# Layer 1's experts: gate and up weights side by side in DRAM, an expert in two transfers

### Which function is being tuned?

```
xs = jnp.repeat(x, K, axis=0)[sort_idx]
group_sizes = jnp.bincount(flat_idx, length=E).astype(jnp.int32)
gate = jax.lax.ragged_dot(xs, w_gate, group_sizes)
up = jax.lax.ragged_dot(xs, w_up, group_sizes)
down = jax.lax.ragged_dot(jax.nn.silu(gate) * up, w_down, group_sizes)
unsort = jnp.argsort(sort_idx)
routed = (down[unsort].reshape(T, K, H) * tkw[..., None]).sum(axis=1)
shared = jax.nn.silu(x @ sw_gate) * (x @ sw_up) @ sw_down
return (routed + shared).reshape(hidden_states.shape)
```

### Which lines change?

In DRAM the host lays gate and up of each expert side by side, 512 rows of 512 values in the place of two times 512 rows of 256. A partition takes four neighbouring rows, now one stretch of 8 KB, where it took four stretches of 1 KB from each of two tensors. The down weights (two neighbouring rows of 2 KB in a partition, 4 KB together) are written as one flat stretch. The semaphore counts go from three transfers to two. The layout in SBUF and the order of the work stay.

```diff
 def expert_weights(sp, I, W, e, s, sem):
 
-    for a, name in ((0, "wg1"), (1, "wu1")):
-        sp.dma_start(W["wgu"][:, s, :, a * F1:(a + 1) * F1], I[name][bass.ds(e, 1), :, :]
-                     .rearrange("o (p k) f -> p (o k) f", k=KH)).then_inc(sem, 16)
-    sp.dma_start(W["wd"][:, s, :, :], I["wd1"][bass.ds(e, 1), :, :]
-                 .rearrange("o (p c) n -> p (o c) n", c=F1 // P)).then_inc(sem, 16)
+    sp.dma_start(W["wgu"][:, s, :, :].rearrange("p k f -> p (k f)"), I["wgu1"][bass.ds(e, 1), :, :]
+                 .rearrange("o (p k) f -> p (o k f)", k=KH)).then_inc(sem, 16)
+    sp.dma_start(W["wd"][:, s, :, :].rearrange("p c n -> p (c n)"), I["wd1"][bass.ds(e, 1), :, :]
+                 .rearrange("o (p c) n -> p (o c n)", c=F1 // P)).then_inc(sem, 16)
...
-                    hold(sp, landed[s], 1 + 48 * (turn + (1 if s >= AHEAD else 0)), c["held"])
+                    hold(sp, landed[s], 1 + 32 * (turn + (1 if s >= AHEAD else 0)), c["held"])
...
-                    sp.wait_ge(sem["ahead"], 1 + 48 * AHEAD)
+                    sp.wait_ge(sem["ahead"], 1 + 32 * AHEAD)
...
-    i["wg1"], i["wu1"], i["wd1"] = (f(a["L1_ffn_" + n]) for n in ("w_gate", "w_up", "w_down"))
+    i["wgu1"] = f(np.concatenate([a["L1_ffn_w_gate"], a["L1_ffn_w_up"]], 2))
+    i["wd1"] = f(a["L1_ffn_w_down"])
```

### What does the profiler show before the change?

The page is one execution under the profiler, slowest core; times in us unless marked ns, Lnnn a source line. Parts: engine busy times, 40 slices in busy tenths (PEclk is TensorE's granted clock), DMA queues, the critical chain, the costliest instruction groups (busy, mean ns, idle before and its releaser), DMA issues. The chain is left out here.

```text
span 3239.0 us, 33981 instructions
## 1 busy us (share of the span) xinstructions
PE 2781.0 (86%) x9571; PEld 1266.8 (39%) x9572; DVE 1424.4 (44%) x2607; ACT 773.3 (24%) x1190; POOL 1104.0 (34%) x705
## 2 busy tenths in 40 slices
PE   5988975978999877689889988548999999999994
PEld 2343332433444333233333334213555555554552
DVE  7999998411001231376575645201333333332331
ACT  4756733200000010134333421000111111111110
POOL 2777665033000120154645323650222222222222
PEclk8999999989999998889999989779999999999997
DMA  3343232112100699730671004532666656766553
GB/s 124 111 107 107 68 71 80 71 44 71 53 0 26 233 349 327 193 100 1 172 197 54 1 27 175 201 154 83 153 148 144 135 114 137 192 147 146 105 92 55
DMA packets 280806, 385.98 MB, mean 119 GB/s; under 512 B 48514, under 2 KB 165059, under 8 KB 280706
## 3 DMA queue, kind: packets, MB, share of 16 engines
q1 hardware_dynamic: 212434, 243.23, 24.1%
q0 software_dynamic: 45376, 97.18, 14.8%
q10 hardware_dynamic: 22896, 44.30, 4.7%
HBM read 237.10 MB, written 160.27 MB: 123 GB/s over the span
## 5 line engine op out<-in xcount | busy, mean ns | idle before, releaser
L1975 PE MATMUL e_psg<-e_wgu,e_xsT 128*128 x1272 | 580.9, 600 | 3.7 <-SPq L1818 1.9
L1845 POOL DMA_INDIRECT out_x<-e_yo,e_dest x159 | 246.5, 1550 | 746.1 <-DMA out_x<-e_yo,e_dest 568.8
L285 POOL TENSOR_TENSOR hc<-hs,bcst 128x1024 f32<-128x1024 f32 x128 | 300.6, 2349 | 175.7 <-DVE ps_b L505 169.8
L1975 PEld LDWEIGHTS e_psg<-e_wgu,e_xsT 128*128 128x128 f32 x1272 | 229.9, 191 | 235.5 <-issue 235.0
L630 PE MATMUL ps_y<-hc,ident 128*128 128x512 f32 x512 | 242.6, 612 | 88.2 <-POOL hc L285 88.0
L1991 PE MATMUL e_pso<-e_wd,e_hT 128*128 x636 | 299.4, 593 | 4.1 <-DVE e_hT L1919 4.1
L511 DVE TENSOR_TENSOR_SCAN hs<-dA,ps_b 128x1024 f32<-128x1024 f32 x128 | 292.6, 2286 | 6.7 <-ACT dA L415 2.4
L1924 DVE TENSOR_TENSOR e_h<-e_psg,e_sg 128x256 f32<-128x256 f32 x159 | 67.4, 424 | 480.7 <-ACT e_sg L1864 480.7
L1223 PE MATMUL r_ps_t<-r_wd,r_h 128*128 128x512 f32 x480 | 214.2, 608 | 48.2 <-DVE r_h L972 24.7
L972 DVE TENSOR_TENSOR r_h<-r_ps_u,r_sg 128x512 f32<-128x512 f32 x60 | 41.3, 691 | 431.9 <-PE r_ps_u L1204 254.7
L1864 ACT ACTIVATE e_sg<-e_psg 128x256 f32<-128x256 f32 x159 | 60.9, 383 | 578.4 <-PE e_psg L1975 578.4
(11 more groups left out here) (414 smaller groups left out, 3714.6 us busy)
## 6 DMA issues: line engine op xcount, KB each, us to landing
e_xs<-slots_in ACTq DMA_DIRECT2D x159, 272.0 KB
slots_in<-zeros SPq DMA_DIRECT2D x160, 256.0 KB, 2.3
bcst<-bc_rows SPq DMA_DIRECT2D x128, 256.0 KB, 4.2
e_wgu<-in_wg SPq DMA_DIRECT2D x32, 512.0 KB
e_wgu<-in_wu SPq DMA_DIRECT2D x32, 512.0 KB
e_wd<-in_wd SPq DMA_DIRECT2D x32, 512.0 KB
e_w<-in_wg SPq DMA_DIRECT2D x11, 1408.0 KB
e_w<-in_wu SPq DMA_DIRECT2D x11, 1408.0 KB
```

What stands on the lines that cost most here:

```text
L285: pool.tensor_tensor(hc[:, it % 2, half(h), :], hs[:, it % 2, half(h), :], bc(bcst[:, q, 1, :], 1, HB), ALU.mult).then_inc(sem["hc"], 1)
L1845: pool.indirect_dma_start(out[:, :], bass.IndirectOffsetOnAxis(dest[:, q, 0:1], 0), yo[:, q, :], None, bounds_check=T + P - 1, oob_is_err= ...
L1975: j = pe.matmul(ps_g[:, q % 2, :], xsT[:, q % 2, k, :], wgu[:, bass.ds(e % RING, 1), k, :], start=k == 0, stop=k == KH - 1)
```

### What were the times without the change?

| what | us |
| --- | --- |
| median of three executions | 3258.51 |
| the profiled execution, its own time | 3240.78 |
| the profiled execution, its span | 3239.0 |
| gate and up products, first and last start | 2243.5, 3189.2 |
| GpSimd's adds, first and last start | 2257.4, 3229.7 |
| GpSimd idle before its adds: for the add before / for ScalarE's `e_yo` | 568.8 / 158.8 |
| one add, from issue to landing: least, median, most | 4.5, 4.8, 9.8 |
| TensorE idle before gate and up products, in all / for weights | 3.7 / 1.9 |
| SyncE waits at refills for TensorE's down products (28) | 661.3 |
| span 2243 to 3189: share of TensorE busy, granted clock | 0.97 to 1.00, 0.99 to 1.00 |

### What was predicted before the run?

The prediction took the chain of scatter-adds in layer 1's expert stage to bound the kernel, nearly in balance with TensorE. A 14 us gain and a 14 us loss cancel on the median of 3258.5 us: 3258 us, range 3220 to 3300 us.

### What happened to the run time?

New time over old: 1.0088, so slower.

| | before | after |
| --- | --- | --- |
| median of 24 executions each, us | 3243.7 | 3271.7 |
| ratio, with its 95% interval | | 1.0088 (1.0068 to 1.0109) |
| span of the profiled execution, us | 3239.0 | 3278.9 |
| gate and up products, last start | 3189.2 | 3228.1 |
| GpSimd's adds, first and last start | 2257.4, 3229.7 | 2257.9, 3269.6 |

A forecast was written before the change was run, and what follows sets the result against it.

The forecast's parts named there:

- What bounds the stage: Layer 1's expert stage: scatter-adds, each waiting for the one before to land, end the kernel; 5.82 us undisturbed, TensorE 5.87.
- the forecast's 63 us: Delay of the scatter-adds by traffic beside them, 967 us passed against 904 us, about 2.3 us for each of 28 refills.
- What earlier weights are worth: Expert stage: TensorE hardly waits for weights, 1.9 us in all, so earlier weights alone are worth nothing.
- The sum is about nil: Adds at 28 refills: 14 us gained by cheaper weight traffic, taken back by half a microsecond more for each refill.
- The mechanism named for the loss: An engine serves a begun 8 KB weight row longer before the add's 2 KB rows; half a microsecond more per refill.
- The strongest rival: Add waits for nearly the whole transfer: two microseconds more at 28 refills, 3315 us; slower by over 1%: chance 0.24.

### Why was the prediction wrong?

**What bounds the stage: right.** The forecast said that the adds, each waiting for the landing of the one before, are the path that ends the kernel, at 5.7 to 5.8 us undisturbed, and that traffic beside them is the delay on it. The traces bear that out: in 153 of the 159 adds of the kernel before, and 154 of the changed one, the tile had been ready for more than 5.9 us when its add started, and the changed kernel's stage is longer by what its adds are longer, 39.4 us over the 158 steps from one add's start to the next. With sixteen places for finished tiles in the changed kernel TensorE's last gate product started at 3190.5 us, 38 us sooner than without them, and the last add only at 3264.3. One reading in it was off by a tile: it counted 967 us, up to 3224.07, for 158 steps, and that is the time of 157. The last add started at 3229.7, and over 5.75 us for each of 158 steps 63.8 us were delay, so that the forecast's 63 us is still about right.

**What earlier weights are worth: right.** Nothing. An expert's weights cost a DMA engine 4.43 us and not 4.76, and TensorE waited for them 1.9 us in all before and 0.8 us after.

**"The sum is about nil": this is the step that failed.** It set a gain of 14 us for the adds (a tenth of the weights' traffic less) against a loss of 14 us (half a microsecond more for each of the 28 refills, the loads of a later expert's weights). No gain shows: the traffic did get 7% cheaper, but the adds got slower in sum. The loss was set too small. Count as excess what a step from add to add takes over 5.75 us: at the refills it rose from 62.6 to 80.8 us, 18.2 us or 0.65 us net for each refill. For the refills issued 1.0 to 2.4 us after an add's start it is 1.4 us with rows of 1 KB and 2.7 us with rows of 8 KB, over the traces of all kernels. The mechanism named for the loss was that a long row holds an engine while an add's rows wait. It fits what refills shortly after an add's start cost, and was weighed too light there. It says nothing of the moment, which counts too: 2.4 to 4.6 us after an add's start a refill costs 2.9 us with rows of 1 KB and 2.7 with rows of 8 KB, and later than that the long rows are the cheaper ones, 2.7 us beside 4.0. The changed kernel issued 16 of its 28 refills in that middle stretch, the kernel before 3. How much of the 18.2 us is the longer rows' own price and how much the shift of the moments stays open.

**A term was missing from the sum.** A slower add does not only delay the next. Once the adds are eight tiles behind, as many as there are places for finished tiles, VectorE waits for their count, ScalarE's load of the next tile goes out about 1 us after every add, and the two meet on the DMA engines: such an add took 6.49 us and not 5.75, with no weights near. The changed kernel had 23 such adds and 17.9 us in them, the kernel before 4 and 1.0 us. With sixteen places for finished tiles in the changed kernel the excess away from the refills fell from 22.4 to 10.3 us, and the ratio to the kernel before was 1.0054 (1.0029 to 1.0079), where it is 1.0088 (1.0068 to 1.0109) with eight. The two intervals overlap a little, so the size of this share, and not its presence in the trace, is what stays less certain. With the load moved behind the scaling of the tile before, no add had a load 1 us behind it, and the ratio was 1.0052 (1.0030 to 1.0074); but there TensorE waited for its tiles and set the pace, so that this run does not measure the share.

**The main cause of the measured 0.9%** is the length of the weights' rows, with the order of work as it stands. With the same two transfers but rows of 2 KB the kernel took 3254.5 us, 1.0023 times the kernel before; with three transfers, as before the change, but rows of 4 KB it took 3283.2 us, 1.0101 times. So neither the number of transfers nor the weights side by side in DRAM is to blame. In another order of work the long rows need not cost anything: with ScalarE's load behind its scaling in both kernels, the one with rows of 8 KB took 3265.8 us and the one with rows of 1 KB 3273.0. The packets' own times say what a turn costs: 46 ns for a row of 1 KB, 84 for 2 KB, 159 for 4 KB and 309 for 8 KB (medians). An add's own rows took no longer when weights were beside them (on the mean 205 ns in the changed kernel at the adds hit by a refill, 208 before, 257 in an add alone), so the add waits ahead of its rows and between them: at the adds hit by a refill the first row began 3.23 us after the add's start in the kernel before and 3.44 us in the changed one, 2.14 us in an add alone, and the rows took 2.71 and 3.22 us from first to last, 2.35 us alone.

**The strongest rival** was that an add waits for nearly the whole transfer, 2 us more for each refill and 3315 us. It had the right direction and the forecast's own mechanism, and three times what the refills cost more (56 us beside 18.2). The forecast, 3258 us, was itself set on a median of 3258.5 us from three executions; 24 of them gave 3243.7, so that the measured 3271.7 us lies 13 us over the forecast, but the change cost 28 us. The time alone so looks nearer to the forecast than the change was.

### What carries over to other kernels?

Longer rows make a transfer cheaper and can make its neighbours dearer. Where a short transfer with a wait behind it is the critical chain, and a bulk load is only prefetch, the bulk load's row length can be a cost on the chain: look at what the chain's transfers take when the bulk load falls among them, by when it falls, before coalescing. The moment can be worth as much as the row length. And where a ring's backlog can reach its limit, look at what all engines do at that limit; they fall into one fixed order, and that order may put two transfers on top of each other every time. When the profile says which engine ended a wait on two conditions, compare the times: here it named ScalarE for tiles that had been ready for a whole tile's time and more.

### What did the runs show of the hardware that was not expected?

An add in flight was nearly untouched by 1.57 MB in rows of 1 KB issued 1.2 us after its start (6.18 us beside 5.75 alone), and took 9.03 us beside the same bytes in rows of 8 KB. Over all traces the price of a refill, on the add under way and the next together, depends on the moment with rows of 1 KB, 1.4 to 4.0 us; with rows of 8 KB it is about 2.7 us from 1.0 us after the add's start on. Why the late moments are cheaper with long rows, 2.7 us and not 4.0, no run explains.

A load of 272 KB issued about 1 us after an add delays the add's first row and not the rows between. In the changed kernel an add's first row of data began 2.14 us after its start when alone and 2.98 us with such a load, and its rows then took 2.21 us from first to last, beside 2.35 us alone.
